# Expert stage: weights copied per tile from a resident buffer by ScalarE, and a tile table with every list's first tile at the front

## What was changed

- The first weights of all eight experts (2.6 MB) are loaded once per expert stage into `wbuf`. ScalarE's queue issues these eight loads right after its last copy-out of attention, ahead of its share of POST.
- In round 0 tile k is the first tile of expert k's list: its record load has a constant address and needs no table, and its weights are read straight from `wbuf`.
- From round 1 on, ScalarE copies the expert's 644 columns from `wbuf` into one of four tile buffers (`wtile`) in place of the load from DRAM, two tiles ahead.
- The table is computed from small products on TensorE over (expert, place) pairs in place of passes of 576 elements on DVE. The chain of steps on DVE goes from 32 to 13, and waits for TensorE twice.
- SyncE waits for the scattered records first, issues the eight loads of round 0, and only then waits for the table.
- Buffers move: `hidT` to `onorm`/`onormT`, three tile buffers to `oT`, the last stage's `last_rows` from `shared` to the attention stacks; the transposed records go through another PSUM bank. DVE has round 1 unrolled.

```diff
@@ ScalarE, end of attention(ph)
                 copy_out(ph, B - 1, GROUPS - 1)
+                for k in range(E):
+                    act.dma_start(wbuf[:, k, :],
+                                  a["wstream"][k * P:(k + 1) * P, :]).then_inc(f["weights"], 16)
                 for name in POST:
                     side(ph, name, B)
@@ ScalarE, experts(n)
+                def copy_weights(i, k):
+                    e = expert(i, k)
+                    act.wait_ge(f["y_copied"], ROUND * (i + r0) + k - 3)
+                    nc.scalar.copy(wtile[k % 4], flat[:, ds(e * WREC, WREC)]).then_inc(f["w1_copied"], 1)
...
-                def load_weights(i, k, first_round):
-                    e = act.value_load(tile_tab[0:1, 0, ds(ROUND * i + k, 1)], min_val=0, max_val=E - 1)
-                    if not first_round:
-                        act.wait_ge(f["y_copied"], ROUND * (i + r0 - 1) + k + 1)
-                    act.dma_start(wbuf[:, k, :], a["wstream"][ds(e * P, P), :]).then_inc(f["loaded"][k], 16)
-
-                act.wait_ge(f["table"], n + 1)
-                for k in range(ROUND):
-                    load_weights(0, k, True)
                 rows(0, 0)
...
                 with act.Fori(1, ROUNDS - 1) as i:
                     for k in range(ROUND):
                         relu(i, k)
                         rows(i + (k + 1 == ROUND), (k + 1) % ROUND)
-                        load_weights(i + (k > 1), (k - 2) % ROUND, False)
+                        copy_weights(i + (k + 2 >= ROUND), (k + 2) % ROUND)
@@ SyncE, experts(n)
+                sp.wait_ge(att["ab"[n]]["scattered"], B * NT * TOPK * 16)
...
+                for k in range(ROUND):
+                    load(0, k, LIST * k)
                 sp.wait_ge(f["table"], n + 1)
-                sp.wait_ge(att["ab"[n]]["scattered"], B * NT * TOPK * 16)
...
@@ VectorE, experts(n)
+                chain.link(nc.vector.tensor_tensor(lay[:], counts[:], list_of, ALU.mult))
+                chain.link(nc.vector.tensor_reduce(count, lay[:], axis=X_AXIS, op=ALU.add))
+                chain.link(nc.vector.tensor_scalar(taken, above, count, None, ALU.is_lt))
+                nc.vector.tensor_copy(filled[:], taken).then_inc(f["filled"], 1)
...
+                dve.wait_ge(f["coded"], 2 * n + 1)
+                chain.link(nc.vector.tensor_copy(number, misc[:, 0:2]))
+                for k in range(2):
+                    chain.mark(nc.vector.tensor_scalar(chosen[:, k, :], tile_no, number[:, k:k + 1], taken[:, k:k + 1],
+                                                       ALU.is_equal, ALU.mult))
...
+                dve.wait_ge(f["coded"], 2 * n + 2)
+                chain.link(nc.vector.tensor_copy(tile_tab[0:32, 0, :], expert_at[0:32, :]))
...
@@ TensorE, experts(n)
-                pe.wait_ge(f["table"], n + 1)
+                def table():
+                    pe.wait_ge(f["filled"], 3 * n + 1)
+                    nc.tensor.matmul(misc[:, 0:1], before, filled[:, 0:1], start=True, stop=True)
...
-                def up(i, k):
+                def up(i, k, first_round=False):
                     pe.wait_ge(f["xT_copied"], ROUND * (i + r0) + k + 1)
+                    if not first_round:
+                        pe.wait_ge(f["w1_copied"], ROUND * (i - 1 + n * (ROUNDS - 1)) + k + 1)
...
+                table()
                 rows(0, 0)
-                up(0, 0)
+                pe.wait_ge(f["weights"], E * 16 * (n + 1))
+                up(0, 0, True)
                 rows(0, 1)
                 for k in range(1, ROUND):
-                    step(0, k, expert(0, k - 1), k - 1 < 2)
+                    step(0, k, k - 1, k - 1 < 2, True)
+                pe.wait_ge(f["table"], n + 1)
```

More of the change, by code:

```diff
@@ L42 @@
 AHEAD = 8
+PLACES = LIST // P
 NO_LIST = E * LIST
@@ L52 @@
 POOL_STEPS = 10
-FFN_STEPS = 32
+FFN_STEPS = 13
 SCALE = float(1.0 / np.sqrt(np.float32(HD)))
@@ L137 @@
 C_IDENT, C_COS, C_SIN, C_PICK, C_BASE, C_IDS, C_ROW = 0, 128, 640, 1152, 1184, 1216, 1224
-C_END = 1228
+C_SEL, C_ABOVE, C_SPAN, C_TILE = 1228, 1236, 1238, 1240
+C_END = 1312
 def build_program(nc, a, out):
@@ L166, in build_program @@
         row_index = const[:, C_ROW:C_ROW + 1]
-        tilepos = sb("tilepos", [P, TILES, E])
-        cbf = sb("cbf", [P, 5, P], BF16)
-        ident_bf, mask_s, mask_t, before, ones_bf = (cbf[:, i, :] for i in range(5))
+        list_of = const[:, C_SEL:C_SEL + E]
+        above, span = const[:, C_ABOVE:C_ABOVE + 2], const[:, C_SPAN:C_SPAN + 2]
+        tile_no = const[:, C_TILE:C_TILE + TILES]
+        cbf = sb("cbf", [P, 6, P], BF16)
+        ident_bf, mask_s, mask_t, before, ones_bf, codes = (cbf[:, i, :] for i in range(6))
         half = sb("half", [P, NT * 2 * H])
@@ L229, in build_program @@
         slots = sb("slots", [P, TOPK, NT], I32)
-        lay = sb("lay", [P, 8, E])
-        lay_i = sb("lay_i", [P, 2, E], I32)
-        tile_f = sb("tile_f", [P, 2, TILES])
+        lay = sb("lay", [P, E])
+        fill = sb("fill", [P, 8])
+        filled = sb("filled", [P, 2], BF16)
+        chosen = sb("chosen", [P, 2, TILES], BF16)
+        covered = sb("covered", [P, 2, TILES], BF16)
+        tile_f = sb("tile_f", [P, TILES])
         tile_tab = sb("tile_tab", [P, 2, TILES], I32)
@@ L242, in view, with weights_of @@
                                                   **dict(zip(names, shape)))
-        last_rows = shared[:].rearrange("p (b k t d) -> p b k t d", b=B, k=TOPK, t=NT)
+        last_rows = [stacks_f32[b // 6][:, b % 6 * TOPK * S:(b % 6 + 1) * TOPK * S].rearrange(
+            "p (k t d) -> p k t d", k=TOPK, t=NT) for b in range(B)]
         rec_in = view(0, AHEAD, REC)
[L247 to L252, removed]
+        wbuf = view(AHEAD * REC, E, WREC)
+        xgT = view(AHEAD * REC + E * WREC, 2, P)
+        yrow = view(AHEAD * REC + E * WREC + 2 * P, 4, D)
+        hidT = [onorm[:], onormT[:].rearrange("p (j n) -> p j n", n=P)]
+        wtile = [oT[:].rearrange("p c n -> p (c n)")[:, i * WREC:(i + 1) * WREC] for i in range(3)]
+        wtile.append(shared[:, AHEAD * REC + E * WREC + 2 * P + 4 * D:][:, 0:WREC])
+        def weights_of(k, first_round):
+            return wbuf[:, k, :] if first_round else wtile[k % 4]
         ps = ctx.enter_context(nc.psum_tensor("ps", [P, 8, 512], F32))
@@ L276, in build_program @@
         FFN = ("dve table xT_ready xT_copied h_ready0 h_ready1 h_copied0 h_copied1 "
-               "y_ready y_added y_copied id_ready")
+               "y_ready y_added y_copied id_ready filled coded w1_copied")
         f = sems("f_", FFN)
         f["loaded"] = [sem(f"f_loaded{k}") for k in range(AHEAD)]
+        f["weights"] = sem("f_weights")
         f["scattered"] = [sem(f"f_scattered{k}") for k in range(4)]
-        last = sems("end_", "combined stored dve final_step")
+        last = sems("end_", "combined stored dve")
         last_loaded = f["loaded"]
@@ L506, in experts, with load, next_load @@
                 r0 = n * ROUNDS
-                sp.wait_ge(f["table"], n + 1)
-                sp.wait_ge(att["ab"[n]]["scattered"], B * NT * TOPK * 16)
-                def load(i, k, first_round):
-                    slot = sp.value_load(tile_tab[0:1, 1, ds(ROUND * i + k, 1)], min_val=0, max_val=NO_LIST)
-                    if not first_round:
-                        sp.wait_ge(f["y_copied"], ROUND * (i + r0 - 1) + k + 1)
-                    sp.dma_start(rec_in[:, k, :], list_dram[ds(slot, P), :]).then_inc(f["loaded"][k], 16)
-                for k in range(ROUND):
-                    load(0, k, True)
+                sp.wait_ge(att["ab"[n]]["scattered"], B * NT * TOPK * 16)
+                def load(i, k, slot):
+                    sp.dma_start(rec_in[:, k, :], list_dram[ds(slot, P), :]).then_inc(f["loaded"][k], 16)
+                def next_load(i, k):
+                    slot = sp.value_load(tile_tab[0:1, 1, ds(ROUND * i + k, 1)], min_val=0, max_val=NO_LIST)
+                    sp.wait_ge(f["y_copied"], ROUND * (i + r0 - 1) + k + 1)
+                    load(i, k, slot)
+                for k in range(ROUND):
+                    load(0, k, LIST * k)
+                sp.wait_ge(f["table"], n + 1)
                 with sp.Fori(1, ROUNDS) as i:
                     for k in range(ROUND):
-                        load(i, k, False)
+                        next_load(i, k)
             def rows_written(n):
@@ L806, in experts, with expert @@
                 r0 = n * ROUNDS
+                def expert(i, k):
+                    return act.value_load(tile_tab[0:1, 0, ds(ROUND * i + k, 1)], min_val=0, max_val=E - 1)
+                def copy_weights(i, k):
+                    e = expert(i, k)
+                    act.wait_ge(f["y_copied"], ROUND * (i + r0) + k - 3)
+                    nc.scalar.copy(wtile[k % 4], flat[:, ds(e * WREC, WREC)]).then_inc(f["w1_copied"], 1)
+                flat = wbuf.rearrange("p e n -> p (e n)")
                 def rows(i, k):
@@ L809, in rows, with relu @@
```

(118 more changed lines are left out.)

39 lines of the change are left out of this document (12 added, 27 removed).

## The computation

```python
B, N, C, F, E, K = (2, 256, 128, 512, 8, 2)
x_flat = x.reshape(-1, Cc)                       # 4096 tokens here
logits = jnp.einsum('tc,ec->te', x_flat, router_w)
probs = jax.nn.softmax(logits, axis=-1)
top_w, top_idx = jax.lax.top_k(probs, K)
top_w = top_w / (jnp.sum(top_w, axis=-1, keepdims=True) + 1e-09)
h = jnp.einsum('tc,efc->tef', x_flat, w1) + b1[None]
h = jax.nn.relu(h)
y = jnp.einsum('tef,ecf->tec', h, w2) + b2[None]
sel = jnp.take_along_axis(y, top_idx[:, :, None], axis=1)
out = jnp.einsum('tkc,tk->tc', sel, top_w)
...
x = x + _L0_attn_a_ref(_layernorm(x, axis=-1), ...)
x = x + _L0_ffn_ref(_layernorm(x, axis=-1), ...)
x = x + _L0_attn_b_ref(_layernorm(x, axis=-1), ...)
x = x + _L0_ffn_ref(_layernorm(x, axis=-1), ...)
```

## Baseline

| what | value |
|---|---|
| median of three runs | 1668.19 us |
| profiled execution: its own time | 1668.29 us |
| profiled execution: span | 1666.3 us |
| PE busy | 1229.4 us (74%) |
| DVE busy | 1150.1 us (69%) |
| ACT busy | 781.9 us (47%) |
| POOL busy | 502.9 us (30%) |
| HBM read / written | 99.69 MB / 48.07 MB |
| first expert stage: table written by DVE | 556.74 to 570.60 us |
| first expert stage: first product with expert weights | 580.02 us |
| first expert stage: last product | about 724.1 us |
| products per tile at full clock, first layer / second layer | 0.89 us / 0.89 us |
| ACTq weight loads | 144 of 322 KB |

### One profiled run, no edit

How to read it: one execution, slowest core, us unless ns; L and a number is a source line. 1 busy time by engine, 2 the same in 40 slices (tenths; PEclk the granted TensorE clock), 3 DMA queues, 4 the chain that set the end, 5 groups by cost and what they waited for, 6 DMA issues and landing times.

```text
span 1666.3 us, 32299 instructions
## 1 busy us (share of the span) xinstructions
PE 1229.4 (74%) x8800; PEld 699.5 (42%) x8913; DVE 1150.1 (69%) x3236; ACT 781.9 (47%) x1814; POOL 502.9 (30%) x465
## 2 busy tenths in 40 slices
PE   2588888889887199942467778787878788629993
PEld 1244444445443199941122323232323222219993
DVE  5676786787773566634778788878888788256764
ACT  0155555455555044412256666566666566504441
POOL 3210322322222245532423233424341401224551
PEclk9899999999998599965679999889999999959996
DMA  3321202202200278811220202121211210027885
GB/s 120 106 116 61 89 25 74 92 22 73 92 15 15 90 205 243 247 56 59 65 75 23 80 28 87 43 71 33 81 51 51 62 40 15 14 90 213 244 250 157
DMA packets 114820, 148.79 MB, mean 89 GB/s; under 512 B 17256, under 2 KB 84080, under 8 KB 114525
## 3 DMA queue, kind: packets, MB, share of 16 engines
q1 hardware_dynamic: 85256, 82.75, 15.8%
q10 hardware_dynamic: 20736, 47.49, 10.6%
q0 software_dynamic: 8704, 17.06, 2.9%
HBM read 99.69 MB, written 48.07 MB: 89 GB/s over the span
## 4 chain that ended last, share of the span: by engine, by line
PE 50%; DVE 20%; issue 11%; ACT 9%; DMA 4%; SPq 2%; ACTq 1%; POOL 1%; DVEq 0%; another core or an unknown queue 0%; POOLq 0%
PE ps L1583 8%; PE ps L1422 8%; PE ps L1596 8%; PE ps L1406 7%; PE ps L1388 6%; DVE negmax L1208 5%; ACT shared L698 4%; DMA stacks<-maxparts 2%; PE ps L1448 2%; PE ps L1509 2%; PE ps L1391 1%; SPq L473 1%; PE ps L1409 1%; DVE xn L889 1%; ACT oT L706 1%
## 5 line engine op out<-in xcount | busy, mean ns | idle before, releaser
L1208 DVE TENSOR_REDUCE negmax<-ps 128x1 f32<-128x512 f32 (+3 forms) x864 | 551.1, 662 | 208.7 <-PE ps L1391 113.8
L698 ACT ACTIVATE shared<-ps 128x512 f32<-128x512 f32 (+3 forms) x1024 | 500.7, 519 | 407.7 <-PE ps L1409 211.6
L1388 PE MATMUL ps<-stacks 128*128 128x512 bf16 (+3 forms) x969 | 322.6, 360 | 108.2 <-DVE negmax L1208 67.6
L1406 PE MATMUL ps<-stacks 128*128 128x512 bf16 (+3 forms) x967 | 335.6, 359 | 90.2 <-ACT shared L698 61.4
L1422 PE MATMUL ps<-shared,vones 128*16 128x512 f32 (+3 forms) x2048 | 241.7, 545 | 5.1 <-ACT oT L706 1.6
L1388 PEld LDWEIGHTS ps<-stacks 128*128 128x128 bf16 x1024 | 103.0, 101 | 305.0 <-DVE negmax L1208 204.0
L1406 PEld LDWEIGHTS ps<-stacks 128*128 128x128 bf16 x1024 | 101.5, 100 | 263.1 <-ACT shared L698 198.6
L609 POOL DMA_INDIRECT expert_lists<-rec_out,slots x128 | 126.6, 989 | 243.4 <-DVE rec_out L1174 208.4
L669 POOL DMA_INDIRECT expert_rows<-shared,row_ids x144 | 141.1, 980 | 177.0 <-DVE shared L1330 153.5
L1583 PE MATMUL ps<-shared 128*128 128x128 f32 x1152 | 158.0, 282 | 14.3 <-ACT shared L810 14.3
L815 ACT ACTIVATE shared<-ps,shared 128x128 f32<-128x128 f32 x288 | 89.9, 363 | 164.9 <-PE ps L1583 148.1
(11 more groups left out here) (190 smaller groups left out, 1479.5 us busy)
## 6 DMA issues: line engine op xcount, KB each, us to landing
shared<-in_wstream ACTq DMA_DIRECT2D x144, 322.0 KB
part_blocks<-parts SPq DMA_DIRECT2D x96, 144.0 KB
stacks<-part_blocks SPq DMA_DIRECT2D x64, 216.0 KB
part_blocks<-parts SPq DMA_DIRECT2D x96, 128.0 KB
stacks<-part_blocks SPq DMA_DIRECT2D x64, 192.0 KB
shared<-expert_lists SPq DMA_DIRECT2D x144, 66.0 KB
ystage<-expert_rows SPq DMA_DIRECT2D x16, 256.0 KB, 5.3
shared<-expert_rows SPq DMA_DIRECT2D x16, 256.0 KB
```

Source lines behind the costliest of these rows:

```text
L698: nc.scalar.activation(probs[:, quad % 4, h, 0:w], ps[:, SBANKS + i % EBANKS, 0:w], ACT.Exp, scale=SCALE).then_inc(s["exp_done"], 1)
L1208: nc.vector.tensor_reduce(negmax[:, half, :].rearrange("p (g t q) -> p g t q", g=2, q=NT)[:, g, h0:h0 + nh, q], ps[:, i % SBANKS, 0:nh * w ...
L1388: mm = nc.tensor.matmul(ps[:, i % SBANKS, o:o + w], qstacks[odd][:, first_tile(g) + h, q * P:(q + 1) * P], kstacks[odd][:, first_head(g) + ...
L1406: mm = nc.tensor.matmul(st[:, 0:S - q0], kstacks[odd][:, first_head(g) + h, kt * P:(kt + 1) * P], qstacks[odd][:, first_tile(g) + h, q0:S] ...
```

## Timing with the edit

The kernel now needs 1.4% less time.

The kernel after takes 1645.44 us (median of four runs, 1639.99 to 1645.80) against 1668.13 us before (median of four, 1667.23 to 1669.05): a ratio of 0.9857, 95% interval 0.9828 to 0.9885. It is 22.7 us faster, about four times the 6 us forecast, and outside the range of 1655 to 1671 us.

A forecast was written before the change was run, and what follows sets the result against it. TensorE was taken to bound running expert stages at 1.89 us per tile, with ScalarE holding up their start. 1668.2 - 9 (net start gain, both stages) + 3 (steady tiles) = 1662 us, range 1655 to 1671.

The forecast's parts named there:

- TensorE bounds the stage once it runs, at 1.89 us per tile: Running expert stage: first products 0.89 us, transpose 0.11 and second products 0.89 make the 1.89 us between tiles.
- The start hangs on ScalarE, worth 6.0 us per stage: Start of each expert stage: load issues and table leave ScalarE's path; first product near 574.0 instead of 580.0 us.
- The eight loads ahead of the closing part of attention give back 0.9 to 2.0 us per stage: Before the onormT copy: eight issues need 7 to 8.1 us against 6.14 us idle; 0.9 to 2.0 us come back.
- ScalarE ties with TensorE, 3 us lost: Steady tiles: ScalarE needs 1.88 to 1.98 us against 1.89; 128 copied tiles cost 0 to 11 us, 3 taken.
- nothing else in the stage changes: Expert stages: 1.89 us between tiles; the sum has only start, load and steady-tile terms, none for the last round.

The follow-up runs named there:

- the eleven added passes: Kernel after with eleven extra DVE passes of 576 elements in the table's chain, making the table ready some 8.7 us later; 1644.28 us, ratio 0.9868.

## Afterwards

### Why the prediction was wrong

**Main cause of the measured 22.7 us.** The first tiles of each expert stage no longer wait for what stood behind the table of tiles, the eight weight loads on ScalarE above all: about 18 us. A second part, 8 us, came from the last round of each stage, where ScalarE had waited on its own two last weight loads. About 3 us were given back in the steady tiles. For the first part: with a slow table put into the new kernel it took 1644.3 us, no more than the 1645.4 without; with the slow table and the weight loads behind it, 1663.8 us; with the loads behind the short table, 1649.7 us. So it is the loads behind a late table that cost the time, and either cure alone gives most of it. For the second: with the two last weight loads alone moved behind the ReLUs in the old kernel it took 1660.0 us against 1668.6.

**TensorE bounds the stage once it runs, at 1.89 us per tile: right, up to the last round.** Tiles start 1.896 us apart before and after, outside the turns of the rounds, while 42 MB less were read from HBM.

**The start hangs on ScalarE, worth 6.0 us per stage: the right place, too small.** The forecast took the weight loads and the table off the path to the first product. It measured 9.0 us. From the two traces of stage 1: 0.9 us because POOL's last scatters are no longer slowed, 2.7 because SyncE's load issue starts 1.3 us after the end of the last scatter's issue in place of 4.0 (it no longer waits for the table), 1.5 because the record load takes 2.0 us to the transpose in place of 3.5, and 4.0 because ScalarE is free to copy the records. These sizes are read from the traces; no run put SyncE's loads alone back behind the table. The record load took 3.5 and 3.1 us in the two stages before, where weight loads were issued beside it, 2.9 us in one stage of a run with constant addresses where they were too, and 1.8 to 2.0 us where they were not. The forecast had allowed 2 us for the scatter to land after its issue, kept 3.5 us for the load as it was beside the weight traffic, and gave POOL nothing.

For POOL's 0.9 us there is a page that bears on it. The Trainium skill, "SBUF — State Buffer", in its section "SBUF: two separate sides", says that a DVE instruction with two SBUF inputs and a GpSimd instruction that reads SBUF shut each other out of a shared pair of ports. The trace agrees in part. Beside DVE passes over two SBUF tensors of 576 elements, three of POOL's scatter issues took 1.20 to 1.28 us before, and three took 1.15 to 1.29 us beside the eleven added passes; without such passes they took 0.96 us. But issues that began at 560.7 and 566.6 us beside such a pass, and the first one beside the added passes, took 0.96 us too, so a pass at the same time does not always delay the issue.

**The eight loads ahead of the closing part of attention give back 0.9 to 2.0 us per stage: wrong.** They gave back nothing: that part took 25.3 and 25.7 us with them, and the same in the old kernel, without them, when only its last two weight loads were moved. The price per issue was taken from the burst of the old stage, 1.0 us each, and in that burst each issue has its register load with it. With constant addresses eight issues take 4.1 to 4.4 us, and ScalarE had 6.7 to 7.1 us of idle time.

**ScalarE ties with TensorE, 3 us lost: the tie is right, the size in part luck.** The weight copy was put at 0.73 us and took 0.729 (0.59 us scaled from 512 to 644 columns is 0.74). ScalarE has no idle time left ahead of most ReLUs, and 0.8 and 2 us are lost in the two stages. But 3 us was picked from a span of 0 to 11 for a loss spread over 128 tiles, and the loss stands at the turns of the rounds alone, of which the forecast said nothing. That ScalarE's lack of slack causes these is argued from their place and from its rows; no run isolates it.

**The step that failed most: nothing else in the stage changes.** The forecast took 1.89 us per tile for the whole stage and put the last round at nothing, without a reason. It was worth 8.0 us of the 16.7 by which the forecast missed; the starts were 6.0 us too small, and the 3.0 us for the loads were never paid. The stage before lasted 144.1 us where 72 tiles of 1.896 us are 136.5. 2.5 us of the difference lie between the first three tiles, at the low clock; 4.0 us were the stall in the last round and the low clock behind it; the last 1.1 us are the second products of the last tile. The stall shows in the source as well. In the loop, ScalarE loads into a buffer only behind the ReLU of a tile that comes two after the one that last used it. The last round asked for both remaining buffers ahead of its first ReLU, and the second of them was still in use by the tile just before.

With the true sizes the sum closes: 18.0 us at the starts, 8.0 in the last rounds, less 2.9 in the steady tiles, is 23.1 us. The traces differ by 22.4, and the rest lies ahead of the scatters (0.6 us longer in sum) and in small differences elsewhere.

### What to carry to other kernels

Multiply the steady pitch by the number of tiles and compare it with the length of the stage. What is left over is startup, the turns of the loops and the last round, and it can be worth more than the change at hand. When a loop's last round is written out, look for a wait that the loop had placed later in an engine's order: an engine that waits for a free buffer ahead of its share of the current tile stops everyone who needs that share.

Give the first tiles addresses that need no computed table, and place their bulk loads where the transfer queues are idle. When two changes clear the same wait, try each alone: here a short table or early loads would each have given most of the gain at the start. The cost of a burst of loads is its issue on the engine and its landing, and both must be off the path.

### What was not expected of the hardware

- An issue of a 322 KB load on ScalarE's queue took 0.48 to 0.55 us with a constant address (8 in 3.84 to 4.41 us) and 1.0 us with the address read into a register from SBUF just before (8 in 8.11 us).
- 2.6 MB of loads delayed small scatters issued beside them: with the loads moved behind the short table, the records' loads, which wait for the scatters, began 5.9 and 5.1 us after the start of the last scatter's issue in the two stages, not 2.3. DMA engines carried about 400 GB/s meanwhile, by the transfer view of that run in slices of 0.6 us:

```profile
GB/s 0 0 108 0 108 13 108 0 108 29 70 276 289 286 405 374 382 414 393 402 426 402 382 124 0 94 137 150 151 123 135 75 0 0 0 0 0 0 0 0
```

- A stall of 2.1 us of TensorE was followed by some 3 us at the lower of its two clocks, 1.2 in place of 2.4 GHz (granted clock 0.50 from 709 to 712 us, in stage 2 from 1624 to 1627 us), and so cost 4.0 us in each stage. Taking the stall out took this low stretch with it.
